# Cross-attention scores: two 128-row products per head, with the low context projected per head under the high one, in place of three 96-row products over both heads

## The chip, the core and the metric

The kernel runs on one core of one Trainium2 chip. TensorE (PE, with its weight loads shown apart as PEld), VectorE (DVE), ScalarE (ACT), GpSimd (POOL) and SyncE (SP, which here only issues transfers) run side by side and wait for each other through semaphores. The metric is the device time of one launch in microseconds.

## The reference, cut to what matters

```
h = layernorm(x, g1, b1);  x = attention(h, h, wq1, wk1, wv1, wo1) + bo1 + x
h = layernorm(x, g2, b2);  x = attention(h, ctx, wq2, wk2, wv2, wo2) + bo2 + x
h = layernorm(x, g3, b3);  a, gate = split(h @ w_ff1 + b_ff1)
out = (a * gelu(gate)) @ w_ff2 + b_ff2 + x

attention: q = x @ wq, k = cond @ wk, v = cond @ wv, 16 heads of 64
           softmax(q k^T / 8) v, then @ wo
```

All in f32. x is 8 x 256 x 128 (batch, queries, width), ctx is 8 x 1601 x 96 (batch, context rows, width).

## The kernel before, in words

Nothing is done per head on the keys: `wq` and `wk` of a head are multiplied once (the tiles `a` and, for the context, `a2`), so that a query is projected straight into the 96 dimensions of the context, and the context itself is the key. Values are folded with `wo` in the same way (`bm`). To keep f32 precision every operand is held as two f32r parts, high and low, and a product is made of three: high by high, high by low, low by high.

The work is a self-attention stage (SELF), a cross-attention stage (CROSS) and the feed-forward. CROSS, some three quarters of the time, is 8 batches of 8 **pairs** of heads. One pair has 2 x 256 query columns, side by side (512), and the 1601 context rows in 13 **tiles** of 128 keys (the last one 65). A pair is 13 **steps**. In step t TensorE's program has, in this order: the scores of tile t+3 (so step 10 begins the next pair), extra work of that step, and the values of tile t.

- `scores` (L1327 to L1329): three products of 512 columns into one of three PSUM banks: `ct_hi` x `q_hi`, `ct_hi` x `q_lo`, `ct_lo` x `q_hi`. The key part is the stationary operand (96 rows), the query part streams. A 97th row, ones in `ct_hi` and minus the row maximum in `q_hi`, subtracts the maximum in the first product.
- ScalarE takes two exponentials of each tile from the bank (L693 to `p_32`, L694 to `p_hi`), VectorE makes `p_lo` (L967), and `values` are three products of 512 columns (L1353, L1354, L1356). A score bank is written again three tiles later, after its exponentials.
- Extras: step 0 projects the queries of the pair after next (`queries`, L1115 to L1117, six products of 256 columns; ScalarE copies `q_hi` at L616, VectorE makes `q_lo` at L932). Steps 1 to 12 hold 16 `maxima` products of 400 columns for the pair after next (L1300, weights `q_hi`), two of them in steps 3, 6, 9 and 12, which VectorE reduces (L948). Step 2 has the output products of the pair before (L1260), step 3 their scaling on ScalarE (L660). In the sixth pair of a batch steps 5, 7, 9 and 11 transpose the next batch's context (L1128), which ScalarE and VectorE split into `ct_hi` and `ct_lo`.
- SP issues, per pair, one small transfer into `p_lo` after the last tile's exponentials (L470) and four that put the maxima of the pair after next into row 96 of `q_hi` (L456); per batch three for `cn_end` (L438 to L440) and three that load the context (L430 to L432).

A function `plan` lays the steps out by rule; each engine's program walks the same plan, so the order on an engine is fixed by it.

Of the kernel before, what the change touches and what calls it, by code (L numbers as in the profile page):

```python
# [121 lines left out]
def build(nc, x, ctx, w, out):  # L122
# [4 lines left out]
    SKP = CT * P  # L127

# [9 lines left out]
    with ExitStack() as stack:  # L138
# [6 lines left out]
        def sem(name):  # L145
# [22 lines left out]
        a_hi = sb("a_hi", [P, H, P], F32R)  # L168
        a_lo = sb("a_lo", [P, H, P], F32R)
        a2_hi = sb("a2_hi", [P, H, DC], F32R)  # L170
# [8 lines left out]
        ct_lo = sb("ct_lo", [DC + 1, 2, SKP], F32R)  # L179
# [16 lines left out]
        w1_hi = sb("w1_hi", [P, 2 * sh.FF], F32R)  # L196
        w1_lo = sb("w1_lo", [P, 2 * sh.FF], F32R)
        w2 = sb("w2", [P, FC, D])

# [27 lines left out]
        wt2_ready, wt2_dve, wt2_act, a2_ready, a2_hi_done, a2_lo_done, b_made, b_copied = (  # L227
            sem(n) for n in ("wt2_ready", "wt2_dve", "wt2_act", "a2_ready", "a2_hi_done", "a2_lo_done",
                             "b_made", "b_copied"))
# [4 lines left out]
        for st in STAGES:  # L234
            S[st.name] = {n: sem(f"{st.name}_{n}") for n in (
                "scores_ready", "exp_done", "plo_done", "pv_done", "q_ready", "qhi_done", "qlo_done",
                "mx_ready", "mx_read", "quarter_ready", "negm_ready", "u_copied", "out_ready", "rden_made",
                "out_read", "half_added", "pair_added", "batch_added", "zhi_done", "zlo_done", "chi_done", "vhi_done",
                "vlo_done", "prow_in", "ctx_ready", "ctx_read") + LN}
# [30 lines left out]
        def mx_count(st, pr):  # L270
# [7 lines left out]
        SELF_FIRST = {0: ("wt", 0), 1: ("wt", 1), 2: ("wt", 2), 4: ("wt", 3), 5: ("a", 0), 6: ("a", 1), 7: ("ctx", 0)}  # L278
        SELF_LAST = {0: ("ctx", 1), 1: ("ctx", 2), 2: ("ctx", 3), 3: ("cz", None)}
        CROSS_FIRST = {(0, 1): ("wt", 4), (0, 3): ("wt", 5), (0, 5): ("b", 4), (0, 7): ("b", 5), (0, 9): ("b", 6),  # L280
                       (0, 11): ("b", 7), (1, 6): ("a", 2), (1, 8): ("a", 3)}
# [24 lines left out]
        def plan(st, pr, last):  # L306
# [7 lines left out]
            if st is SELF:  # L314
# [16 lines left out]
                if first and pr.hp in SELF_FIRST:  # L331
                    steps[1].append(SELF_FIRST[pr.hp])
                if last:
                    if pr.hp in SELF_LAST:
                        steps[1].append(SELF_LAST[pr.hp])
                    if pr.hp == 4:
                        steps[0].append(("cq", (C0, prep_ps)))
                    for t in range(st.nt):
# [16 lines left out]
            if first:  # L355
                for k in range(CT):
                    if (pr.hp, k) in CROSS_FIRST:
                        steps[k].append(CROSS_FIRST[pr.hp, k])
            if prep:
                steps[4].append(("z", None))  # L360
                for k in range(4):
                    steps[5 + 2 * k].append(("prep", k))
            return steps, nxt
# [6 lines left out]


# [27 lines left out]

        def wt2_bank(i):  # L400
            return prep_ps if i < 4 else o_ps

        def a2_bank(i):
            return prep_ps if i < 2 else o_ps
# [37 lines left out]
        def mrows(sp, st):  # L442
            s = S[st.name]

            def row(pr):
# [6 lines left out]
                for j in range(4):  # L452
                    if st is CROSS and isinstance(pr.g, int) and pr.g == 0:

                        sp.wait_ge(s["quarter_ready"], j + 1)
                    sp.dma_start(q_hi[AUG:AUG + 1, q, j * P:(j + 1) * P].bitcast(F32),  # L456
                                 negm[:, q, j:j + 1].bitcast(F32)).then_inc(s["mrow_in"][q], 16)

            def body(pr, last):
                if st is CROSS and pr.hp == 0 and not last:  # L460

                    sp.wait_ge(s["vlo_done"], (pr.b + 1) * len(SPLITS))
                    sp.wait_ge(s["ctx_ready"], (pr.b + 1) * 4)
                    load_context(sp, pr.b + 1)
                if st is CROSS:
                    if pr.hp == NP_ - 1 and not last:
                        load_end(sp, pr.b + 1, (pr.bs + 1) % 2)
                    k = st.slot(pr.hp, CT - 1)
                    sp.wait_ge(s["exp_done"], (pr.g + 1) * CT)
                    sp.dma_start(p_lo[sh.CLAST:sh.CLAST + LEFT, k, :].bitcast(F32),  # L470
                                 p_hi[TWICE:sh.CLAST, k, :].bitcast(F32)).then_inc(s["prow_in"], 16)
                nxt = pr.next(st.ahead, last)
# [3 lines left out]
            if st is CROSS:  # L476
                load_end(sp, 0, 0)
            for pr in ahead_pairs(st):
# [7 lines left out]
            else:  # L486

                sp.wait_ge(wt2_ready, 2)
# [35 lines left out]

        @block.gpsimd
        def _(pool):
# [8 lines left out]
            def add_pairs(st):  # L535
# [3 lines left out]
                def body(pr, last):  # L539
                    if st is SELF and 4 <= pr.g < 4 + len(SPLITS):  # L540
                        split_context(pool, 0, 0, pr.g - 4)
                    if st is CROSS and not last and 1 <= pr.hp <= len(SPLITS):

                        pool.wait_ge(s["pv_done"], pr.b * (NP_ * CT))
                        split_context(pool, pr.b + 1, (pr.bs + 1) % 2, pr.hp - 1)
# [44 lines left out]
            g.memset(ct_hi[AUG:AUG + 1].bitcast(F32), 1.0).then_inc(ones_set, 1)  # L590
            pool.wait_ge(ones_set, 1)
            g.memset(cn_hi[:, :, :, DC:DC + 2].bitcast(F32), 1.0).then_inc(ones_set, 1)
# [21 lines left out]
        def _(act):  # L614
# [20 lines left out]
            def wt2_copy(i):  # L635
                if i >= 4:
                    act.wait_ge(wt2_ready, i + 1)
                    copy(wt[:, i // 2, 4 * (i % 2):4 * (i % 2) + 4, 0:DC],
                         bank_view(wt2_bank(i), DC)).then_inc(wt2_act, 1)

            def a2_high(i):
                if i >= 2:
                    k = A_ORDER[i]
                    act.wait_ge(a2_ready, i + 1)
                    copy(heads(a2_hi, k % 2, k // 2, DC), bank_view(a2_bank(i), DC)).then_inc(a2_hi_done, 1)
# [27 lines left out]
            def queries(st, pr, bank):  # L673
# [3 lines left out]
                copy(q_hi[0:st.qrows, pr.hp % st.nq, :], bank[0:st.qrows, :]).then_inc(s["qhi_done"], 1)  # L677

            def attention(st):
# [17 lines left out]
                def body(pr, last):  # L697
                    steps, nxt = plan(st, pr, last)
                    for t in range(st.nt):
# [5 lines left out]
                        for what, arg in steps[t]:  # L705
# [8 lines left out]
                            if what == "wt":  # L714
                                wt2_copy(arg)
                            if what == "a":
                                a2_high(arg)
# [818 lines left out]
```

## Time and profile before

| | us |
|---|---|
| median of 3 runs (1865.18 to 1867.51) | 1867.18 |
| the profiled execution, its own time | 1865.91 |
| its span from first to last instruction | 1863.7 |
| PE busy | 1841.4 (99%) |
| DVE busy | 1456.8 (78%) |
| ACT busy | 1324.2 (71%) |
| SELF until 354.9, start of CROSS until 377, CROSS until 1815, feed-forward after | |

The page gives each engine's busy time as a share of the span; matmul ends are modelled and overlap the next start, so the cost of a matmul on TensorE is read from start to start in the timeline, not from its mean duration. The chain of waits follows the last instruction back to what released it at each step.

### The profile page before, as it was taken

What the parts mean: (1) busy time and instruction counts of PE and PEld (TensorE: products, weight loads), DVE (VectorE), ACT (ScalarE), POOL (GpSimd) and SP (SyncE); (2) the same over time, 40 slices, a digit from 0 to 9 for tenths busy, and PEclk for the clock granted to TensorE, in tenths of its full rate; (3) what the DMA queues carried; (4) which work ended last, traced back from release to release, by engine and by line L of the source; (5) the groups of instructions that cost most, each with busy time, mean ns of one, the idle gap of its engine ahead of it and who ended that gap; (6) DMA issues with size and microseconds to landing.
All of it is one profiled execution on the core that took longest, in us unless ns stands there. A gap on an engine that the chain in (4) does not pass through costs nothing.

```text
span 1863.7 us, 27816 instructions
## 1 busy us (share of the span) xinstructions
PE 1841.4 (99%) x9372; PEld 1516.1 (81%) x9372; DVE 1456.8 (78%) x2894; ACT 1324.2 (71%) x2784; POOL 321.7 (17%) x391
## 2 busy tenths in 40 slices
PE   7999999999999999999999999999999999999998
PEld 6888888778888888888888888888888888888877
DVE  5777777778878887888787878788888888878865
ACT  3788888767777777777777777777777776777773
POOL 1433333301110111111011101110111011101011
PEclk9999999999999999999999999999999999999999
DMA  5000000010000000000000000000000000000000
GB/s 126 1 2 2 1 2 2 2 32 1 1 2 15 1 1 16 1 1 1 16 1 1 1 16 1 1 1 16 1 1 1 16 1 1 2 1 1 1 1 24
DMA packets 99053, 14.88 MB, mean 8 GB/s; under 512 B 90912, under 2 KB 97952, under 8 KB 98912
## 3 DMA queue, kind: packets, MB, share of 16 engines
q1 hardware_dynamic: 96304, 12.76, 4.5%
q8 instruction: 76, 1.25, 0.3%
q10 hardware_dynamic: 2608, 0.34, 0.2%
q14 instruction: 65, 0.53, 0.1%
HBM read 11.08 MB, written 1.05 MB: 7 GB/s over the span
## 4 chain that ended last, share of the span: by engine, by line
PE 97%; DVE 1%; DMA 1%; ACT 0%; issue 0%; SPq 0%; POOL 0%; ACTq 0%; DVEq 0%
PE bank L1327 12%; PE bank L1328 12%; PE bank L1329 12%; PE bank L1353 11%; PE bank L1356 11%; PE bank L1354 11%; PE bank L1300 10%; PE bank L1260 6%; PE bank L1115 2%; PE bank L1116 2%; PE bank L1117 2%; PE bank L1296 2%; PE bank L1347 1%; PE bank L1343 1%; PE bank L1500 1%; PE bank L1128 1%
## 5 line engine op out<-in xcount | busy, mean ns | idle before, releaser
L693 ACT ACTIVATE p<-bank 128x512 f32<-128x512 f32 x960 | 581.7, 606 | 266.0 <-PE bank L1329 265.8
L948 DVE TENSOR_REDUCE mxp<-bank 128x1 f32<-128x400 f32 (+1 forms) x1024 | 561.6, 570 | 189.7 <-PE bank L1300 170.7
L967 DVE TENSOR_TENSOR p_lo<-p,p_hi 128x512 fp32r<-128x512 f32 (+1 forms) x960 | 676.1, 705 | 13.7 <-ACT p_hi L694 12.7
L694 ACT ACTIVATE p_hi<-bank 128x512 fp32r<-128x512 f32 x960 | 582.3, 607 | 0.0
L1327 PE MATMUL bank<-q_hi,ct_hi 97*128 97x512 f32 x832 | 329.6, 396 | 2.3 <-DMA q_hi<-negm 2.3
L1328 PE MATMUL bank<-q_lo,ct_hi 96*128 96x512 f32 x832 | 329.5, 396 | 0.0
L1329 PE MATMUL bank<-q_hi,ct_lo 96*128 96x512 f32 x832 | 329.0, 395 | 0.0
L1300 PE MATMUL bank<-ct_hi,q_hi 96*128 96x400 f32 (+1 forms) x1024 | 311.7, 347 | 1.6 <-DVE mxp L948 1.3
L1353 PE MATMUL bank<-p_hi,cn_hi 128*97 128x512 f32 x768 | 312.5, 407 | 0.0
L1356 PE MATMUL bank<-p_lo,cn_hi 128*97 128x512 f32 x768 | 302.9, 394 | 0.5 <-DVE p_lo L967 0.5
L1354 PE MATMUL bank<-p_hi,cn_lo 128*97 128x512 f32 x768 | 301.6, 393 | 0.0
L568 POOL TENSOR_TENSOR o_sum<-o_sb,o_sum 128x256 f32<-128x256 f32 x112 | 86.5, 772 | 1130.2 <-ACT o_sb L660 1130.2
L1300 PEld LDWEIGHTS bank<-ct_hi,q_hi 96*128 96x128 f32 x1024 | 192.4, 188 | 48.6 <-DVE mxp L948 3.7
L1327 PEld LDWEIGHTS bank<-q_hi,ct_hi 97*128 97x128 f32 x832 | 156.6, 188 | 59.8 <-DMA q_hi<-negm 3.0
L1328 PEld LDWEIGHTS bank<-q_lo,ct_hi 96*128 96x128 f32 x832 | 158.2, 190 | 36.7
L1329 PEld LDWEIGHTS bank<-q_hi,ct_lo 96*128 96x128 f32 x832 | 158.3, 190 | 36.3
L1356 PEld LDWEIGHTS bank<-p_lo,cn_hi 128*97 128x97 f32 x768 | 124.6, 162 | 53.9 <-DVE p_lo L967 0.9
L660 ACT ACTIVATE o_sb<-bank,rden 128x128 f32<-128x128 f32 x512 | 145.8, 372 | 30.4 <-DVE rden L901 30.2
L932 DVE TENSOR_TENSOR q_lo<-bank,q_hi 128x512 fp32r<-128x512 f32 (+1 forms) x128 | 88.1, 688 | 85.7 <-ACT q_hi L616 85.6
L616 ACT ACTIVATE u_sb<-bank 128x512 f32<-128x512 f32 (+1 forms) x128 | 78.8, 616 | 93.8 <-PE bank L1347 82.0
L1353 PEld LDWEIGHTS bank<-p_hi,cn_hi 128*97 128x97 f32 x768 | 125.0, 163 | 20.4 <-ACT u_sb L616 0.8
L1260 PEld LDWEIGHTS bank<-bm,u_sb 128*128 128x128 f32 (+1 forms) x1024 | 133.8, 191 | 7.9
(117 smaller groups left out, 2033.8 us busy)
## 6 DMA issues: line engine op xcount, KB each, us to landing
q_hi<-negm SPq DMA_DIRECT2D x512, 0.5 KB, 2.0
craw<-in_ctx SPq DMA_DIRECT2D x8, 576.0 KB
raw<-in_L_xattn_wq SPq DMA_DIRECT2D x2, 512.0 KB, 4.6
wo<-in_L_xattn_wo SPq DMA_DIRECT2D x2, 512.0 KB, 9.4
p_lo<-p_hi SPq DMA_DIRECT2D x64, 4.0 KB
out<-xs SPq DMA_DIRECT2D x4, 256.0 KB, 2.3
xs<-in_x SPq DMA_DIRECT2D x1, 896.0 KB, 16.0
raw<-in_L_xattn_wk SPq DMA_DIRECT2D x1, 512.0 KB, 6.5
```

Source lines behind the costliest of these rows:

```text
L693: nc.scalar.activation(p_32[0:kr, k, :], s_ps[bank][0:kr, :], ACT.Exp, scale=SCALE)
L694: nc.scalar.activation(p_hi[0:kr, k, :], s_ps[bank][0:kr, :], ACT.Exp, scale=SCALE).then_inc(s["exp_done"], 1)
L948: v.tensor_reduce(mxp[:, k, n // 4, n % 4:n % 4 + 1], mx[n % len(mx)][:, 0:MXW[n % 4]], AX.X, ALU.max).then_inc(s["mx_read"], 1)
L967: v.tensor_tensor(out=p_lo[0:kr, k, :], in0=p_32[0:kr, k, :], in1=p_hi[0:kr, k, :].bitcast(F32), op=ALU.subtract).then_inc(s["plo_done"], 1)
L1260: ins = mm(bank[:, j * (D + 2):(j + 1) * (D + 2)], u_sb[0:st.drows, hp % 2, c:c + P], bm[0:st.drows, h, :], start=True, stop=True)
L1300: ins = mm(mx[n % len(mx)][:, 0:xw], q_hi[0:DC, k, c:c + P], ct_hi[0:DC, kp, x0:x0 + xw], start=True, stop=True)
L1327: mm(dst, kh, q_hi[0:r, k, :], start=True, stop=False)
L1328: mm(dst, kh[0:st.qrows], q_lo[0:st.qrows, k, :], start=False, stop=False)
L1329: mm(dst, kl, q_hi[0:st.qrows, k, :], start=False, stop=True).then_inc(s["scores_ready"], 1)
L1353: mm(dst, vh, p_hi[0:kr, k, :], start=t == 0, stop=False)
L1354: mm(dst, vl, p_hi[0:kr, k, :], start=False, stop=False)
L1356: mm(dst, vh, p_lo[0:kr, k, :], start=False, stop=t == st.nt - 1).then_inc(s["pv_done"], 1)
```

## The change

The context rows of a tile become a stationary operand of 128 rows: rows 0 to 95 are the high part, and rows 96 to 127 are 32 rows of `kap`, the low part of the context projected by the head's own `wk` (64 rows per head, so each head has two such operands: with the first and with the last 32 of them). The moving operand gets matching rows: the first 32 dimensions of the plain projected query under `q_hi` (by 32 more columns in `a2_hi`), the last 32 under `q_lo` (by a product of their own, `query_rest`). A tile is then, for each head, two products of 256 columns: operand one with `q_hi`, operand two with `q_lo`; four per tile. Since row 96 is taken, the maximum comes from a product of its own (`ones0` with row 96 of `ct_hi`, 512 columns) for tiles 0 to 2 of a pair only: the tiles after that add onto the bank, and the stationary operand holds the difference of a context row and the one three tiles before.

Per pair this adds four `kap` products on TensorE (384, 512, 384, 384 columns, steps 5 to 8) with a copy on ScalarE each, one `query_rest` product (step 10) with two copies, and eight transfers that put the 32-row pieces of `kap` into the four stationary operands of the next pair (four for tiles 0 to 6, after the second copy; four for the others). Per batch POOL makes the differences, and the seventh pair transposes them (13 more transposes); ScalarE and VectorE split these, while the first context's low part is gone. Eight transfers per batch copy the high parts into the four operands. The preparation of `a2` and of the first batch moves wholly into the first four batches of SELF.

```diff
+        a_both = sb("a_both", [P, 2, H, P], F32R)
+        a2_hi = sb("a2_hi", [P, H, P], F32R)
+        x_new = sb("x_new", [P, 2, SKP], F32R)
+        x_stat = [x_old[:, 0], x_old[:, 1], x_new[:, 0], x_new[:, 1]]
...
+            after = pr.next(1, last)
+            if after:
+                for k in range(4):
+                    steps[(1 if pr.g == 0 else 5) + k].append(("kap", (after, k)))
...
+            if nxt:
+                steps[10].append(("qr", (nxt, m_ps)))
...
+            def kap_rows(pr, n):
+
+                sp.wait_ge(kap_done, 4 * pr.g + 2 * n + 2)
+                if pr.g > 0:
+                    sp.wait_ge(s["scores_ready"], (pr.g - 1) * CT + (7, CT)[n])
+                for i in range(4):
+                    sp.dma_start(x_stat[i][DC:P, KAP_IN[n]].bitcast(F32),
+                                 kap[QROWS * i:QROWS * i + QROWS, KAP_IN[n]].bitcast(F32)).then_inc(kap_in[n], 16)
...
+            def kap_copy(pr, n, bank):
+
+                act.wait_ge(kap_ready, 4 * pr.g + n + 1)
+                copy(kap[:, dcols(n)], bank[:, 0:dwidth(n)]).then_inc(kap_done, 1)
...
+            def kap_fill(pr, n, bank):
...
+                pe.wait_ge(kap_done, 4 * pr.g + n)
+                mm(bank[:, 0:dwidth(n)], wk_r[:, pr.hp * P:(pr.hp + 1) * P], dk_lo[0:DC, dcols(n)],
+                   start=True, stop=True).then_inc(kap_ready, 1)
...
-                    mm(dst, kh, q_hi[0:r, k, :], start=True, stop=False)
-                    mm(dst, kh[0:st.qrows], q_lo[0:st.qrows, k, :], start=False, stop=False)
-                    mm(dst, kl, q_hi[0:st.qrows, k, :], start=False, stop=True).then_inc(s["scores_ready"], 1)
...
+                    if t in (0, 7):
+                        pe.wait_ge(kap_in[t // 7], 16 * KAP_DMAS * (pr.g + 1))
...
+                    if t < NSB:
+
+                        mm(dst[:], ones0[:], ct_hi[:, kp, m_row(pr)], start=True, stop=False)
+
+                    for part, q in enumerate((q_hi, q_lo)):
+                        for hh in range(PAIR):
+                            h = slice(hh * SQ, hh * SQ + SQ)
+                            ins = mm(dst[:, h], x_stat[2 * hh + part][:, c], q[:, k, h], start=False, stop=(part, hh) == (1, 1),
+                                     skip_group_check=t >= NSB)
+                    ins.then_inc(s["scores_ready"], 1)
```

On TensorE, from step 10 of a pair in the middle of CROSS (the next pair's tile 0, here with three products) to the values of the same step, before:

```order
L1327 MATMUL bank<-q_hi,ct_hi 128x512 [waits cross_exp_done,cross_qlo_done,cross_mrow_in0]
L1328 MATMUL bank<-q_lo,ct_hi 128x512
L1329 MATMUL bank<-q_hi,ct_lo 128x512
L1300 MATMUL bank<-ct_hi,q_hi 128x402 [waits cross_mx_read]
L1353 MATMUL bank<-p_hi,cn_hi 97x512 [waits cross_exp_done]
```

The same place after the change (L1510 is the score product, L1505 the one with the maximum, L1471 a maxima product, L1291 `query_rest`, L1536 the first value product; `kap_in0` counts the four transfers for tiles 0 to 6):

```order
L1505 MATMUL bank<-ct_hi,ones 128x512 [waits qr_done,cross_exp_done,kap_in0,cross_qlo_done,cross_mrow_in0]
L1510 MATMUL bank<-q_hi,a_both 128x256
L1510 MATMUL bank<-q_hi,x_new 128x256
L1510 MATMUL bank<-q_lo,a_both 128x256
L1510 MATMUL bank<-q_lo,x_new 128x256
L1471 MATMUL bank<-ct_hi,q_hi 128x402 [waits cross_mx_read]
L1291 MATMUL bank<-zt_hi,wq_r 64x256 [waits cross_qlo_done,kap_done]
L1536 MATMUL bank<-p_hi,cn_hi 97x512 [waits cross_exp_done]
```

Three products of 512 columns became one of 512 and four of 256, one product of 256 columns came in behind the maxima, and the first of them waits for transfers that did not exist. Four steps earlier, in step 6, TensorE has after the change (L1279 is a `kap` product):

```order
L1510 MATMUL bank<-q_hi,a_both 128x256 [waits cross_exp_done]
L1510 MATMUL bank<-q_hi,x_new 128x256
L1510 MATMUL bank<-q_lo,a_both 128x256
L1510 MATMUL bank<-q_lo,x_new 128x256
L1471 MATMUL bank<-ct_hi,q_hi 128x400 [waits cross_mx_read] x2
L1279 MATMUL bank<-w,wk_r 128x512 [waits kap_done]
L1536 MATMUL bank<-p_hi,cn_hi 97x512 [waits cross_exp_done]
```

The `kap` product stands behind the step's maxima and ahead of its values; the transfers that step 10 waits for can start only after its copy.

## Rows read from the trace of the kernel before

**Rows 1.** The page: busy time by engine, and the chain's shares by engine.
```profile
PE 1841.4 (99%) x9372; PEld 1516.1 (81%) x9372; DVE 1456.8 (78%) x2894; ACT 1324.2 (71%) x2784; POOL 321.7 (17%) x391
...
PE 97%; DVE 1%; DMA 1%; ACT 0%; issue 0%; SPq 0%; POOL 0%; ACTq 0%; DVEq 0%
```
**Rows 2.** Busy time in CROSS and in one pair: PE, PEld, DVE, ACT, POOL, clock, DMA.
```profile
377.00:1815.25 1438.25, 1436.93 (x6895) 1161.69 (x6894) 1157.70 (x2219) 1021.96 (x2063) 187.90 (x220) 1.00 0.03 5
...
1008.12:1030.58 22.46, 22.46 (x109) 18.20 (x108) 17.86 (x34) 15.98 (x32) 3.46 (x4) 1.00 0.02 1
```
**Rows 3.** Timeline of TensorE from step 0 of that pair: start, duration, instruction.
```profile
1007.88 0.39 PE L1347 MATMUL bank<-p_lo,cn_end 67*97 67x512 f32 x1
1008.12 0.39 PE L1327 MATMUL bank<-q_hi,ct_hi 97*128 97x512 f32 x1
...
1008.82 0.28 PE L1115 MATMUL bank<-zt_hi,a_hi 128*96 128x256 f32 x1
...
1009.52 0.40 PE L1353 MATMUL bank<-p_hi,cn_hi 128*97 128x512 f32 x1
...
1010.22 0.39 PE L1327 MATMUL bank<-q_hi,ct_hi 97*128 97x512 f32 x1
...
1010.69 0.19 PEld L1300 LDWEIGHTS bank<-ct_hi,q_hi 96*128 96x128 f32 x1
1010.93 0.34 PE L1300 MATMUL bank<-ct_hi,q_hi 96*128 96x402 f32 x1
...
1011.11 0.40 PE L1353 MATMUL bank<-p_hi,cn_hi 128*97 128x512 f32 x1
```
**Rows 4.** Timeline of TensorE in SELF: six products of 256 columns, 128-column weights.
```profile
202.90 0.28 PE L1115 MATMUL bank<-zt_hi,a_hi 128*128 128x256 f32 x1
...
203.60 0.39 PE L1353 MATMUL bank<-p_hi,zn_hi 128*128 128x512 f32 x1
```
**Rows 5.** Groups by shape: products and a weight load.
```profile
L1327 PE MATMUL bank<-q_hi,ct_hi 97*128 97x512 f32 x832 | 329.6, 396 | 2.3 <-DMA q_hi<-negm 2.3
...
L1327 PEld LDWEIGHTS bank<-q_hi,ct_hi 97*128 97x128 f32 x832 | 156.6, 188 | 59.8 <-DMA q_hi<-negm 3.0
...
L1128 PE MATMUL bank<-ident,craw 128*96 128x128 f32 x104 | 16.6, 272 | 0.0
```
**Rows 6.** Timeline: four context transposes, merged.
```profile
1044.97 0.60 PE L1128 MATMUL bank<-ident,craw 128*96 128x128 f32 x4
```
**Rows 7.** Timeline of ScalarE from step 0 of that pair.
```profile
1008.31 0.60 ACT L616 ACTIVATE u_sb<-bank 97x512 f32<-97x512 f32 x1 [1.32 <-PE bank L1347]
1008.81 0.59 ACT L693 ACTIVATE p<-bank 128x512 f32<-128x512 f32 x1
1009.29 0.60 ACT L694 ACTIVATE p_hi<-bank 128x512 fp32r<-128x512 f32 x1
1009.76 0.61 ACT L616 ACTIVATE q_hi<-bank 96x512 fp32r<-96x512 f32 x1
```
**Rows 8.** Groups of ScalarE by shape.
```profile
L616 ACT ACTIVATE u_sb<-bank 97x512 f32<-97x512 f32 x64 | 38.2, 597 | 82.0 <-PE bank L1347 82.0
...
L616 ACT ACTIVATE zt_hi<-bank 128x256 fp32r<-128x256 f32 x16 | 6.5, 404 | 7.6 <-PE bank L1246 7.6
...
L616 ACT ACTIVATE wt<-bank 128x384 f32<-128x384 f32 x2 | 1.0, 494 | 2.6 <-PE bank L1192 2.6
```
**Rows 9.** SP's transfers: issue time ns (min, median, max); time to landing; bandwidth in one microsecond.
```profile
L470 SPq DMA_DIRECT2D p_lo<-p_hi x64: 624/629/696, 387.3 to 1813.1; - x64
...
L438 SPq DMA_DIRECT2D cn_end<-cn_hi x8: 876/884/944, 339.9 to 1624.5; - x8
...
DMA to landing us min/median/max: 1.9/2.0/3.8
...
386.00:387.00 1.00, 1.00 (x6) 0.78 (x5) 0.71 (x2) 0.99 (x3) 0.00 (x0) 1.00 1.01 341
```
**Rows 10.** Who waited for whom: total us, times, longest.
```profile
ACT p L693 <- PE bank L1329: 265.8, 501, 1.8
...
DVE mxp L948 <- PE bank L1300: 170.7, 393, 1.6
```

More of the change, by code:

```diff
@@ L362, in plan @@
                     steps[5 + 2 * k].append(("prep", k))
+            if pr.hp + st.ahead == NP_ and not last:
+                for k in range(4):
+                    steps[6 + 2 * k].append(("dprep", k))
             return steps, nxt
@@ L463, in body @@
                     sp.wait_ge(s["ctx_ready"], (pr.b + 1) * 4)
+                    sp.wait_ge(d_ready, (pr.b + 1) * 4)
                     load_context(sp, pr.b + 1)
                 if st is CROSS:
-                    if pr.hp == NP_ - 1 and not last:
+                    after = pr.next(1, last)
+                    new = pr.hp == NP_ - 1 and not last
+                    if new:
                         load_end(sp, pr.b + 1, (pr.bs + 1) % 2)
+                        d_rows(pr.b + 1, 0)
+                        d_rows(pr.b + 1, 1)
+                    if after:
+                        kap_rows(after, 0)
+                    if new:
+                        d_rows(pr.b + 1, 2)
                     k = st.slot(pr.hp, CT - 1)
@@ L477, in mrows @@
                 load_end(sp, 0, 0)
+                sp.wait_ge(S["self"]["q_ready"], B * NP_)
+                for n in range(4):
+                    d_rows(0, n)
+                for n in range(2):
+                    kap_rows(C0, n)
             for pr in ahead_pairs(st):
@@ L541, in body @@
                         split_context(pool, 0, 0, pr.g - 4)
[L542 removed]
+                    if st is SELF and pr.g == 4 + len(SPLITS) + 4:
+                        difference_context(pool, 0)
+                    if st is CROSS and not last and 1 <= pr.hp <= 5:
                         pool.wait_ge(s["pv_done"], pr.b * (NP_ * CT))
[L545 removed]
+                        for n in (pr.hp - 1,) if pr.hp < 5 else (4, 5):
+                            split_context(pool, pr.b + 1, (pr.bs + 1) % 2, n)
+                        if pr.hp == 5:
+                            difference_context(pool, pr.b + 1)
                     if not last and pr.hp == 0:
@@ L675, in queries @@
                 act.wait_ge(s["q_ready"], pr.g + 1)
-                copy(q_hi[0:st.qrows, pr.hp % st.nq, :], bank[0:st.qrows, :]).then_inc(s["qhi_done"], 1)
+                copy(q_hi[:, pr.hp % st.nq, :], bank[:]).then_inc(s["qhi_done"], 1)
             def attention(st):
@@ L721, in body @@
                                 context_group(arg, 0, 0, prep_ps)
+                            if what == "d":
+                                d_high(arg, 0, prep_ps)
+                            if what == "dprep":
+                                d_high(arg, pr.b + 1, o_ps)
+                            if what == "kap" and st is SELF:
+                                kap_copy(C0, arg, prep_ps)
+                            if what == "kap" and st is CROSS:
+                                kap_copy(*arg, m_ps)
+                            if what == "qr":
+                                query_rest(*arg)
                             if what == "cz":
@@ L1372, in body @@
                                 context_group(arg, pr.b + 1, (pr.bs + 1) % 2, o_ps)
+                            if what == "dprep":
+                                if arg == 0:
+                                    pe.wait_ge(s["out_read"], pr.g)
+                                d_group(arg, pr.b + 1, o_ps)
+                            if what == "kap" and st is CROSS:
+                                kap_fill(*arg, m_ps)
+                            if what == "qr":
+                                query_rest(*arg)
                             if what == "q":
                                 if st is SELF:
-                                    prep_copied(pr, last)
+                                    prep_copied(pr)
                                     if isinstance(pr.g, int) and pr.g == 0:
@@ L1392, in body @@
                                 wt_fill(arg)
-                            if what in ("wt", "a") and st is CROSS:
-                                wt2_fill(arg) if what == "wt" else a2_fill(arg)
-                            if what in ("wt", "a", "ctx", "cz") and st is SELF:
+                            if what in ("wt", "a", "ctx", "wr", "d", "kap", "cz") and st is SELF:
                                 after.append((what, arg))
```

293 lines of the change are left out of this document (191 added, 102 removed), and 3 rows, old and new, of the table SELF_PREP.

## The prediction

> **What bounds the kernel now.** I read the page's busy times first, then its chain of waits [rows 1]: TensorE is busy for 99% of the span and holds 97% of the chain, so the end comes later or earlier by whatever TensorE's own stream gains or loses. Next the busy times by stretch [rows 2]: from 377 to 1815 us TensorE is idle for 1.3 of 1438 us, at the full granted clock (1.00, the 2.4 GHz level), and one pair of heads takes 22.46 us with DVE busy 17.86 and ACT 15.98 of them. The waits [rows 10] say the same from the other side: ACT's first exponential waits for a score product 501 times, DVE's maxima wait for their product 393 times, and TensorE waits for neither. Last the timeline of a pair, for what each product costs TensorE. Durations in it overlap (a 512-column product lasts 396 ns in [rows 5]), so I take starts. Three score products and the next start: 1008.12 to 1008.82, 0.233 us each. Six products of 256 columns: 1008.82 to 1009.52, 0.117 each. One maxima product of 402 columns: 1010.93 to 1011.11, 0.18 [rows 3]. Four transposes, by (0.60 - 0.27) / 3: 0.11 each [rows 6, 5]. TensorE's time follows the streamed columns here.
>
> **What the change removes and adds on TensorE.** A tile's scores go from 3 x 0.233 = 0.70 us to 4 x 0.117 = 0.467 us. The four need a new weight load each, of 128 columns. That such loads hide under 256 streamed columns is in SELF: six products with 128-column weights run from 202.90 to 203.60, again 0.117 each [rows 4], though a load by itself is shown as 188 ns [rows 5].
>
> - Scores: 832 tiles x -0.233 = -194 us.
> - The maximum's own product, three a pair: 192 x 0.233 = +45 us.
> - `kap`, four a pair, 384 columns priced near the 402 of [rows 3] at 0.177: 64 x (0.233 + 3 x 0.177) = +49 us.
> - `query_rest`: 64 x 0.117 = +7.5 us.
> - Transposes of the differences: 13 x 8 x 0.11 = +11 us.
> - The preparation that moves from CROSS into SELF is the same work on the same engine and stands between products of a TensorE-bound stage in both places; two new products of 512 columns there add 0.5 us.
>
> Sum: -81 us, and in a pair 22.46 - 13 x 0.233 + 0.70 + 0.76 + 0.12 = 21.0 us.
>
> A rule of the Trainium skill speaks against this: "TensorE: Matmul & The Clock Gate", Part 3, The mechanism, says that a weight load overlaps with running products only when it targets another row group, and all of these fill the rows. By it each of the 1448 added loads would be paid. Rows 3 and 4 do not bear it out: with a load of 188 ns paid, a 256-column product could not start every 0.117 us.
>
> **What is late next.** I walk the new pair step by step with these prices: scores 0.467 (0.70 in steps 10 to 12), maxima 0.18 or 0.36, values 0.70.
>
> *The first maxima of step 1.* Their weights are `q_hi`. ACT makes it in a chain from the previous pair's last value product (start 1007.88): `u_sb` at 1008.31, two exponentials, `q_hi` from 1009.76 to 1010.37 [rows 7], which is 2.25 us after the start of step 0. The product stands at 1010.93, 2.81 us after it, so there is room now. After the change TensorE gets there at 0.467 + 0.70 + 0.70 + 0.467 = 2.33 us, while the product starts 0.24 after its load (1010.69 to 1010.93 [rows 3]) and so at 2.25 + 0.03 + 0.24 = 2.52 at the earliest. Late by 0.19 us in 63 pairs: +12 us. From below this costs 0, if TensorE is held elsewhere in the pair and ACT is ahead; from above 0.4, if ACT arrives a copy late: 25 us.
>
> *The transfers for tile 0.* In step 6 the second `kap` product starts 0.467 + 0.36 = 0.83 us into the step; ACT starts 0.43 us after the start of the product that it waits for (1007.88 to 1008.31 [rows 3, 7]) and copies 512 columns in 0.60 [rows 8]: done at 1.86. Steps 6 to 9 take 1.76 + 1.52 + 1.52 + 1.53 = 6.33 us, so step 10, where the next pair's tile 0 waits, is 4.47 us after that copy. SP then issues four transfers. An issue takes 0.63 us for 2 rows and 0.88 for 65 rows; these have 32 rows, and I take 0.70. A small transfer lands 2.0 us after its issue, and 115 KB at the 341 GB/s of one microsecond adds 0.34 [rows 9]. The last of four lands after 3 x 0.70 + 2.34 = 4.44 us: on the edge. At 0.63 it has 0.24 us to spare, at 0.88 it is 0.51 late, +32 us over 63 pairs. I put +6 us for a mean of 0.1. The trace of before shows no transfer of this shape, so the floor is 0 and the ceiling is a rival below.
>
> *Batch boundaries.* In a batch's last pair SP also issues eight transfers of the high parts (2.6 MB, 7.5 us at 341 GB/s), most of them ahead of those for tile 0; the differences are split in the pair before, with ACT and DVE a step behind. I put 0.7 us for each of 7 boundaries, +5 us (0 to 15). At the start of CROSS 16 transfers go ahead of the first maxima rows; these can be issued during the last SELF pairs, and I count nothing.
>
> *ACT and DVE.* ACT gets 0.60 + 3 x 0.494 for `kap` and two copies of 256 columns, 0.40 each as `zt_hi` [rows 8]: 2.9 us more, 18.9 of about 21.2 in a pair (89%). DVE's splits only change place: 17.9 of 21.2 (84%). The exponentials run two tiles ahead of the values and a score bank comes back after three, more than 4 us, so I count 0. If this cover is gone, TensorE goes at ACT's pace in steps 5 to 8: the first rival.
>
> **Sum.** 1865.9 (the profiled execution; its span is 1863.7, and 2.2 lie around it) - 81 + 12 + 6 + 5 = 1808 us. That execution is 1.3 us under the median of the runs, 0.07%; I leave it so. About 0.2% is what a measurement of this kernel can tell from no change, some 4 us.
>
> **Rivals.**
>
> 1. *ACT sets the pace in steps 5 to 8 (faster, but half of the gain is gone).* There ACT has two exponentials and a copy in each step, 0.50 + 0.59 + 0.49 to 0.60 from its starts and durations [rows 7, 8], 1.6 to 1.7 us, against 1.52 to 1.76 on TensorE, and each copy can start only when TensorE has come to that step, each `kap` product only when the last copy is done. For it: nothing lets ACT catch up before step 9. Against it: the 265.8 us in which ACT waits for scores now [rows 10]. At 0.12 us a step lost, 0.5 a pair: +31 us, 1839.
> 2. *The transfers for tile 0 come late by more than the pair has gained (slower).* Place: the first product of step 10. Price: the time past 4.47 us. The longest landing of a small transfer is 3.8 us [rows 9]; with it the fourth lands at 2.1 + 3.8 + 0.34 = 6.24, 1.77 late in 63 pairs, +112 us in place of the +6: 1914. The new kernel is slower from 0.95 us late ((81 - 12 - 5 - 4) / 63), that is from a landing 5.4 us after the copy. For it: four issues in a row on one engine, eight a pair where there were none, SP's other waits ahead of them. Against it: the median landing is at the shortest (1.9 to 2.0), and DMA engines are busy for 3% of CROSS [rows 2].
> 3. *Loads are paid after all (slower).* 1448 added loads x 0.188 = +272 us, some 2080. This is what the skill's rule above would make; rows 3 and 4 speak against it, and the only new thing would be that the four operands lie in two tensors.
> 4. *The change does little.* The gaps together happen to equal the gain, +59 us on the forecast, within 4 us of before.
>
> **Chances.** Forecast 0.58 (its own range 1786 to 1826: from no late wait at all, -81 with the profiled time, to the upper ends of the first and third together), rival 1 0.24 (1826 to 1855), rival 2 0.12, rival 3 0.02, rival 4 0.04. The range 1785 to 1850 holds the forecast and most of rival 1 and leaves out rivals 2 to 4. Faster: 0.58 + 0.24 = 0.82; within 0.2%: 0.04; slower: 0.14.
>
> **What would show it.** In the new profile the 256-column score products start every 0.117 us, and a middle step without extras takes about 1.35 us (1.53 with two maxima); a middle pair takes 21.0 to 21.4 us. The product with the maximum (L1505) shows little idle time put down to a transfer, the first maxima product some 0.2 us a pair put down to ACT's `q_hi`. ACT is near 90% busy in CROSS, DVE near 84%, the chain still above 90% TensorE. I am wrong if starts of score products are further apart than 0.13 us, if L1505 waits for `kap` transfers by more than 0.5 us a pair, or if TensorE's idle time in CROSS is above some 45 us.

## The result and the profile after

The changed kernel takes 1832.65 us (median of four runs, 1831.32 to 1834.35) against 1867.35 of the kernel before (1865.18 to 1868.57, four runs): a ratio of 0.9813, 95% interval 0.9801 to 0.9824. It is 34.7 us faster where 59 were forecast. The profiled execution took 1834.35 us with a span of 1832.5. The page, to be held against [rows 1]: busy time by engine, and the chain's shares.

```profile
PE 1785.9 (97%) x10824; PEld 1551.3 (85%) x10824; DVE 1444.7 (79%) x2903; ACT 1465.9 (80%) x3196; POOL 358.1 (20%) x424
...
PE 92%; SPq 3%; DVE 2%; DMA 1%; ACT 1%; issue 1%; POOL 0%; ACTq 0%; DVEq 0%
```

TensorE still paces the program, but its share of the chain fell from 97 to 92%, and SyncE's queue, with none of it before, has 3%. That is the first sign that something stands outside TensorE's own stream.

The steady pair is as forecast. The timeline of TensorE around step 0 of the pair shown in [rows 3]; the first six lines are step 12 of the pair before, which scores tile 2 of this pair, and the last two are in step 1:

```profile
1007.89 0.39 PE L1505 MATMUL bank<-ct_hi,ones 97*128 97x512 f32 x1
1008.12 0.28 PE L1510 MATMUL bank<-q_hi,a_both 128*128 128x256 f32 x1
1008.24 0.28 PE L1510 MATMUL bank<-q_hi,x_new 128*128 128x256 f32 x1
1008.36 0.28 PE L1510 MATMUL bank<-q_lo,a_both 128*128 128x256 f32 x1
1008.47 0.28 PE L1510 MATMUL bank<-q_lo,x_new 128*128 128x256 f32 x1
1008.59 0.53 PE L1471 MATMUL bank<-ct_hi,q_hi 96*128 96x400 f32 x2
...
1011.77 0.41 PE L1471 MATMUL bank<-ct_hi,q_hi 96*128 96x402 f32 x1
1012.02 0.40 PE L1536 MATMUL bank<-p_hi,cn_hi 128*97 128x512 f32 x1
```

Four score products take 1008.12 to 1008.59, 0.47 us; step 0 begins at 1009.42, and the first maxima product of step 1 takes 0.25 to the next start, not 0.18. ScalarE's copy of a pair's values (`u_sb`) comes once a pair and so marks pairs; here are two pairs of the second batch, the first of them the batch's third:

```profile
618.16 0.60 ACT L717 ACTIVATE u_sb<-bank 97x512 f32<-97x512 f32 x1 [0.98 <-PE bank L1530]
640.27 0.60 ACT L717 ACTIVATE u_sb<-bank 97x512 f32<-97x512 f32 x1 [0.97 <-PE bank L1530]
661.47 0.60 ACT L717 ACTIVATE u_sb<-bank 97x512 f32<-97x512 f32 x1 [0.98 <-PE bank L1530]
```

The second pair takes 21.20 us, 1.26 less than the 22.46 of [rows 2]; 64 times 1.26 is 81 us. The third pair of the batch takes 22.11. With all 64 marks the programs compare by stretch like this (us; "even" is what 1.26 a pair would give):

| stretch | before | after | difference | even |
|---|---|---|---|---|
| to the last mark of SELF | 354.30 | 362.60 | +8.3 | 0 |
| first batch of CROSS | 201.43 | 213.12 | +11.7 | -10.1 |
| batches 2 to 7, mean of one | 181.35 | 174.03 | -7.3 | -10.1 |
| last batch | 171.62 | 162.82 | -8.8 | -10.1 |
| after the last mark | 48.24 | 49.81 | +1.6 | 0 |

So the first batch gives away 22 us, SELF 8, a later batch 2.8 each, and the rest 3. By the starts on TensorE 3.8 us of SELF are preparation that stood in CROSS before, and 3.9 are new. The waits name the largest piece (who waited for whom: total us, times, longest):

```profile
ACT p L801 <- PE bank L1510: 18.2, 45, 4.3
...
PE bank L1505 <- DMA x_new<-wt: 16.5, 7, 8.1
```

(`kap` lies in the memory of the tile `wt`, and the profile calls it so; `a_both` and `x_new` hold the stationary operands. Pairs of CROSS that have a number here are counted from 0.) TensorE waits 16.5 us for the projected rows, in seven places, and not a little in each pair. ScalarE's waits for scores have gone from 265.8 [rows 10] to 18.2. The two longest of the seven on TensorE's timeline, with two value products after the first:

```profile
402.87 0.77 PE L1505 MATMUL bank<-ct_hi,ones 97*128 97x512 f32 x1 [8.05 <-DMA x_new<-wt]
...
404.83 0.63 PE L1536 MATMUL bank<-p_hi,cn_hi 128*97 128x512 f32 x1
405.26 0.63 PE L1537 MATMUL bank<-p_hi,cn_lo 128*97 128x512 f32 x1
...
433.49 0.77 PE L1505 MATMUL bank<-ct_hi,ones 97*128 97x512 f32 x1 [5.02 <-DMA x_new<-wt]
```

And SyncE's queue ahead of the first:

```profile
390.79 2.41 SPq L503 DMA_DIRECT2D ct_hi<-negm  x4
393.24 0.59 SPq L572 DMA_DIRECT2D raw<-in_L_xattn_w_ff  x1
...
397.58 1.21 SPq L511 DMA_DIRECT2D a_both<-wt  x2
398.83 1.24 SPq L511 DMA_DIRECT2D x_new<-wt  x2
```

The last copy by ScalarE that these rows need:

```profile
379.18 0.60 ACT L717 ACTIVATE wt<-bank 128x512 fp32r<-128x512 f32 x1 [0.61 <-PE bank L1279]
```

It was done at 379.8. SyncE issued the transfers at 397.58, because before them in its program stood the rows of maxima of pair 1. In the first batch these maxima are caught up during pair 0 and came at 390.8. Five weight and context loads followed, then the projected rows. The same picture stands at 426.70 (rows of maxima of pair 2) and 429.25, and smaller at pair 3 (451.90 and 454.79). At pair 4 it is another: SyncE issued these rows as soon as ScalarE's copy was there (476.51), but one issue took 1.88 us. The issues of SyncE into `x_new` (ns: min, median, max):

```profile
L511 SPq DMA_DIRECT2D x_new<-wt x256: 513/592/1879, 360.3 to 1764.2; - x128
```

Two later pairs stop for the same reason, 0.55 us at 1026.47 and 0.60 at 1267.73. The four waits of the first batch are 8.05 + 5.02 + 1.21 + 0.70 = 15.0 us, 14.3 of them behind other work of SyncE. The start of CROSS lost as well. Its first product on TensorE, after the change and before it:

```profile
368.06 0.80 PE L1505 MATMUL bank<-ct_hi,ones 97*128 97x512 f32 x1 [3.89 <-DMA ct_hi<-negm]
...
357.33 0.50 PE L1327 MATMUL bank<-q_hi,ct_hi 97*128 97x512 f32 x1 [1.47 <-DMA q_hi<-negm]
```

SyncE issued the 16 new transfers from 350.39 to 364.03 and the maxima of pair 0, the last of which VectorE had by 362.7, from 364.08 to 366.61.

After the wait of 8.05 us the products of 512 columns start 0.43 us apart, not 0.233: TensorE comes back at the lower of its clocks. The busy times in that stretch (PE, PEld, DVE, ACT, POOL, granted clock, DMA):

```profile
402.00:408.00 6.00, 5.13 (x18) 4.20 (x19) 1.28 (x3) 1.83 (x4) 0.00 (x0) 0.53 0.29 68
```

A clock of 0.53 of full speed is almost all at the 1.2 GHz level.

### The profile page after: what moved, and what is told of

The parts are those of the page before. It is cut to its first block, busy times and chain, and to the rows that moved or that the text cites. A ratio compares the mean times of both kernels' runs of the same rounds, so it can differ in the third digit from the quotient of the medians.

```text
span 1832.5 us, 32352 instructions
## 1 busy us (share of the span) xinstructions
PE 1785.9 (97%) x10824; PEld 1551.3 (85%) x10824; DVE 1444.7 (79%) x2903; ACT 1465.9 (80%) x3196; POOL 358.1 (20%) x424
## 3 DMA queue, kind: packets, MB, share of 16 engines
q1 hardware_dynamic: 134192, 87.77, 21.2%
HBM read 11.08 MB, written 1.05 MB: 7 GB/s over the span
## 4 chain that ended last, share of the span: by engine, by line
PE 92%; SPq 3%; DVE 2%; DMA 1%; ACT 1%; issue 1%; POOL 0%; ACTq 0%; DVEq 0%
PE bank L1510 21%; PE bank L1536 11%; PE bank L1539 11%; PE bank L1537 11%; PE bank L1471 10%; PE bank L1427 6%; PE bank L1505 3%; PE bank L1279 3%; PE bank L1467 2%; PE bank L1450 2%; PE bank L1448 2%; PE bank L1491 2%; PE bank L1449 2%; PE bank L1492 2%; PE bank L1493 2%; SPq L511 1%
## 5 line engine op out<-in xcount | busy, mean ns | idle before, releaser
L801 ACT ACTIVATE p<-bank 128x512 f32<-128x512 f32 x960 | 588.0, 613 | 20.5 <-PE bank L1510 18.2
L1471 PE MATMUL bank<-ct_hi,q_hi 96*128 96x400 f32 (+1 forms) x1024 | 320.4, 354 | 6.3 <-DVE mxp L1069 5.9
L1536 PE MATMUL bank<-p_hi,cn_hi 128*97 128x512 f32 x768 | 313.9, 409 | 0.4 <-ACT u_sb L717 0.4
L1510 PE MATMUL bank<-q_lo,a_both 128*128 128x256 f32 x832 | 234.8, 282 | 0.0
L1510 PE MATMUL bank<-q_hi,x_new 128*128 128x256 f32 x832 | 234.7, 282 | 0.0
L1510 PE MATMUL bank<-q_hi,a_both 128*128 128x256 f32 x832 | 234.6, 282 | 0.0
L1510 PE MATMUL bank<-q_lo,x_new 128*128 128x256 f32 x832 | 234.4, 282 | 0.0
L1510 PEld LDWEIGHTS bank<-q_hi,a_both 128*128 128x128 f32 x832 | 157.9, 190 | 51.8
L1510 PEld LDWEIGHTS bank<-q_hi,x_new 128*128 128x128 f32 x832 | 157.9, 190 | 37.0
L1471 PEld LDWEIGHTS bank<-ct_hi,q_hi 96*128 96x128 f32 x1024 | 176.5, 189 | 12.0 <-DVE mxp L1069 9.9
L717 ACT ACTIVATE wt<-bank 128x384 fp32r<-128x384 f32 (+2 forms) x259 | 134.7, 520 | 59.3 <-PE bank L1279 47.1
L1510 PEld LDWEIGHTS bank<-q_lo,a_both 128*128 128x128 f32 x832 | 157.6, 189 | 0.0
L1510 PEld LDWEIGHTS bank<-q_lo,x_new 128*128 128x128 f32 x832 | 157.4, 189 | 0.0
```

Source lines behind the costliest of these rows:

```text
L717: return nc.scalar.activation(dst, src, ACT.Copy)
L801: nc.scalar.activation(p_32[0:kr, k, :], s_ps[bank][0:kr, :], ACT.Exp, scale=SCALE)
L1471: ins = mm(mx[n % len(mx)][:, 0:xw], q_hi[0:DC, k, c:c + P], ct_hi[0:DC, kp, x0:x0 + xw], start=True, stop=True)
L1510: ins = mm(dst[:, h], x_stat[2 * hh + part][:, c], q[:, k, h], start=False, stop=(part, hh) == (1, 1), skip_group_check=t >= NSB)
L1536: mm(dst, vh, p_hi[0:kr, k, :], start=t == 0, stop=False)
```

## Experiments

**The order of SyncE's queue.** The projected rows of the next pair's first half go out ahead of the wait for maxima, for pairs 1 to 4 of CROSS.

```
 for pr in ahead_pairs(st):
+    if st is CROSS and pr.g == 1:
+        kap_rows(pr, 0)
     row(pr)
...
-    if after:
+    if after and pr.g > 3:
         kap_rows(after, 0)
...
+if st is CROSS and pr.g < 3:
+    kap_rows(nxt, 0)
 if nxt:
     row(nxt)
```

> The order of SyncE's transfers alone is changed, and only for the first four pairs of CROSS: the projected rows of the next pair's first half go out ahead of the wait for that pair's (or a later pair's) maxima, not behind it. Theory A: the products at the start of pairs 1 to 4 waited 15.0 us (8.05, 5.02, 1.21, 0.70) only because SyncE stood before a wait for maxima with finished rows queued behind it, and some 4 us more because TensorE then ran at the lower of its clocks. It expects 1813 to 1818 us against 1832.65 of the changed kernel, no wait of the 256-column score products over 1 us in the first batch, and no stretch of half clock at 402 and 433 us. Theory B: the transfers themselves are slow there, or TensorE is held by the maxima that are caught up in these pairs, so a new wait takes the old one's place: 1829 to 1835 us.

Measured: 1824.81 us, ratio to before 0.977 (0.9754 to 0.9786). That is 7.8 us less, neither theory. Lines after the edit are up to four higher here. On TensorE, pair 1 now starts without a wait and at the full clock, but a new wait has come in pairs 2, 3 and 4 (2.15, 1.84, 2.56 us):

```profile
395.80 0.50 PE L1509 MATMUL bank<-ct_hi,ones 97*128 97x512 f32 x1
...
421.75 0.50 PE L1509 MATMUL bank<-ct_hi,ones 97*128 97x512 f32 x1 [2.15 <-DMA ct_hi<-negm]
...
447.28 0.50 PE L1509 MATMUL bank<-ct_hi,ones 97*128 97x512 f32 x1 [1.84 <-DMA ct_hi<-negm]
```

For pair 3, VectorE had the maxima before SyncE sent them. VectorE's last step on them, on its timeline:

```profile
439.33 0.17 DVE L1083 TENSOR_REDUCE negm<-mxp 128x4 fp32r<-128x16 f32 x1
```

SyncE's queue at that time, where the maxima come last:

```profile
440.59 1.14 SPq L511 DMA_DIRECT2D a_both<-wt  x2
441.77 1.23 SPq L511 DMA_DIRECT2D x_new<-wt  x2
443.36 2.46 SPq L503 DMA_DIRECT2D ct_hi<-negm  x4
```

So the cause found is right and the cure was half wrong: with pair 1 freed, the maxima of pair 3 were ready at 439.5, ahead of ScalarE's second copy in pair 2 (439.96 for 0.60 us), for which the rows must wait. Now these stood in front of finished maxima. For pairs 3 and 4 whichever came second in the queue was late. For pair 2 it was VectorE: the queue was free when its maxima were done at 417.8.

**No transfers of the projected rows.** The wait and the transfers are left out from pair 1 on (`if pr.g > 0: return` in `kap_rows`).

> Left out: the transfers of the projected low context into the stationary operands for every pair but the first (pair 0's rows stay in all), and with them TensorE's waits for these transfers; products and copies stay. Theory A (in the other 59 pairs the transfers, eight a pair, are hidden) expects the time of the kernel with the transfers reordered within 4 us, 1811 to 1818 us. Theory B (they cost something all along, through SyncE's order or TensorE's waits) expects over 0.15 us in each of the 59 pairs on top: under 1806 us.

Measured: 1814.13 us, ratio 0.9714 (0.9699 to 0.9728). It lies in theory A's range, but 10.7 us below the reordered kernel, which theory A put within 4: that kernel still lost time to the order of its queue, so it was not the one to compare with. Steady pairs, by ScalarE's marks:

```profile
580.69 0.60 ACT L717 ACTIVATE u_sb<-bank 97x512 f32<-97x512 f32 x1 [0.98 <-PE bank L1530]
601.92 0.60 ACT L717 ACTIVATE u_sb<-bank 97x512 f32<-97x512 f32 x1 [0.98 <-PE bank L1530]
```

21.23 us without the transfers, 21.20 with them. In a steady pair eight transfers of 96 to 112 KB are free. By the marks of the profiled executions batches 2 to 7 are together 2.5 us shorter without them, and the first batch is 16.5 us shorter (196.6). Pair 2 still waits 2.15 us for its maxima here, with the queue empty: VectorE is busy for 10.9 of the 11 us from 407 to 418, and in the pairs that catch up, its maxima are a limit of their own.

**No projection at all.** In addition the four `kap` products and copies are left out from pair 1 on (`if after:` around them becomes `if False:`).

> Left out, beside the transfers: the four products a pair that project the low context and ScalarE's four copies of them, for every pair but the first. Theory A (TensorE's columns set the pace: 63 pairs of 1664 columns at the measured 0.2335 us for 512, 47.8 us) expects 46 to 50 us below the kernel without the transfers, 1763 to 1770 us if that one takes 1813 to 1818. Theory B (ScalarE paces steps 5 to 8, where its copies of 0.5 us lie) expects more than 60 us below it. Theory C (the products lay in TensorE's waits) expects under 30 us.

Measured: 1768.76 us, ratio 0.9468 (0.9454 to 0.9483): 45.4 us below the kernel without transfers. That is just under theory A's 46 to 50, and the time lies in its 1763 to 1770. Two marks:

```profile
638.43 0.60 ACT L717 ACTIVATE u_sb<-bank 97x512 f32<-97x512 f32 x1 [0.98 <-PE bank L1530]
658.91 0.60 ACT L717 ACTIVATE u_sb<-bank 97x512 f32<-97x512 f32 x1 [0.98 <-PE bank L1530]
```

20.48 a pair, 0.75 less; the columns' price is 0.76. ScalarE lost 2.1 us of work a pair with these copies and the pair gained no more than TensorE's columns, so ScalarE did not set the pace in steps 5 to 8.

**The maximum in every tile.** The differences are undone and each tile opens its bank with the product of 512 columns.

```
-if t < NSB:
+if True:
     mm(dst[:], ones0[:], ct_hi[:, kp, m_row(pr)], start=True, stop=False)
```

> One part of the change undone, with the same result: no differences of tiles; every tile opens its bank with the product of 512 columns that spreads the maxima, and adds its own context to it. POOL's four subtractions a batch are gone too. That is 10 more products in each of 64 pairs. Theory A (each costs its columns on the path: 640 x 0.2335 us = 149 us) expects 1975 to 1985 us. Theory B (ScalarE, 90% busy in CROSS, sets part of the pace already, so part of the saving was never had) expects under 1955 us.

Measured: 1969.41 us, ratio 1.0549 (1.0533 to 1.0565), 136.8 us above the changed kernel: between the theories, nearer to A. The marks of steady pairs:

```profile
661.53 0.60 ACT L713 ACTIVATE u_sb<-bank 97x512 f32<-97x512 f32 x1 [0.98 <-PE bank L1523]
685.06 0.60 ACT L713 ACTIVATE u_sb<-bank 97x512 f32<-97x512 f32 x1 [0.98 <-PE bank L1523]
```

23.53 us, 2.33 more, and ten products of 0.2335 are 2.335: in a steady pair all of it is on the path. What lacks of 149 us lies elsewhere: the third pair of a batch takes 23.6 here, as its neighbours do, so its stop of 0.9 us is gone under the longer pair, and the first batch grew by less. Opening the bank once for every few tiles is thus what makes the change pay; with a maximum in each tile the kernel would be 5.5% slower than before.

**VectorE in the third pair.** The normalisation of the next batch's rows goes from step 1 of the third pair to step 7 of the fourth.

```
-if t == 1 and pr.hp == 2 and not last:
+if (pr.hp, t) == ((2, 1) if st is SELF else (3, 7)) and not last:
     ln_rows(...)
```

What stands there in the changed kernel, on VectorE's timeline:

```profile
620.87 0.41 DVE L1030 TENSOR_TENSOR xs<-o_sum,xs 128x256 f32<-128x256 f32 x1
...
622.28 1.08 DVE L1001 TENSOR_SCALAR z<-xs,mv,rstd 128x128 f32<-128x128 f32 x2
623.41 1.05 DVE L1088 TENSOR_TENSOR p_lo<-p,p_hi 128x512 fp32r<-128x512 f32 x1
```

On TensorE's timeline, the product that waits for the maxima behind these:

```profile
625.00 0.45 PE L1471 MATMUL bank<-ct_hi,q_hi 96*128 96x400 f32 x1 [0.68 <-DVE mxp L1069]
```

> In CROSS VectorE's normalisation of the next batch's rows (1.08 us) is moved from step 1 of the third pair, where the batch's residual sum and the share of GpSimd's split of the context already lie, to step 7 of the fourth. Nothing else is changed. In six batches the third pair takes 22.13 us where its neighbours take 21.2, with a stop of TensorE of 0.67 us for VectorE's maxima. Theory A (the sum of VectorE's work in that place is too long, and any one piece moved away ends it) expects 6 x 0.93 = 5.6 us less, 1826 to 1829 us. Theory B (the stop comes from VectorE and GpSimd at one port, or it goes with the piece to the fourth pair) expects 1831 to 1834 us.

Measured: 1827.37 us, ratio 0.9784 (0.9771 to 0.9798), 5.3 us less, in theory A's range. The third pair, by its marks:

```profile
616.39 0.60 ACT L717 ACTIVATE u_sb<-bank 97x512 f32<-97x512 f32 x1 [0.98 <-PE bank L1530]
637.59 0.60 ACT L717 ACTIVATE u_sb<-bank 97x512 f32<-97x512 f32 x1 [0.98 <-PE bank L1530]
```

21.20, no longer 22.11. VectorE's slowest `p_lo` in that pair:

```profile
620.51 1.22 DVE L1088 TENSOR_TENSOR p_lo<-p,p_hi 128x512 fp32r<-128x512 f32 x1
```

It still takes 1.22 us beside GpSimd's work, and TensorE no longer stops: this work beside GpSimd does not make the stop by itself. Whether any other piece moved away would end it too was not tried. In the kernel before, the third pair took 22.51 beside 22.46: the same work on VectorE was there and fitted.

**Half of the score products.** Left out to see how far ScalarE and VectorE stand behind TensorE: `for part, q in enumerate((q_hi,))` in place of both parts.

> Left out: in CROSS the two of a tile's four 256-column score products that take the low part of the queries (1664 products). Theory A (TensorE sets the pace alone and would do so still) expects 832 x 0.2375 = 198 us less than the changed kernel, 1630 to 1645 us. Theory B (ScalarE with 17.9 and VectorE with 17.8 to 18.4 us of work in a pair of 21.2 stand close behind, and cannot keep to 18.1) expects pairs of 18.9 us or more and 1680 us or more; between the two, what is lost tells how much of a gain on TensorE the other two engines still let through.

Measured: 1733.96 us, ratio 0.9284 (0.9271 to 0.9297): 98.7 us less, half of theory A's 198; the numbers are theory B's. One steady pair's two marks:

```profile
647.16 0.60 ACT L717 ACTIVATE u_sb<-bank 97x512 f32<-97x512 f32 x1 [0.50 <-PE bank L1530]
666.50 0.60 ACT L717 ACTIVATE u_sb<-bank 97x512 f32<-97x512 f32 x1 [0.51 <-PE bank L1530]
```

The busy times of such a pair (columns as above):

```profile
643.00:662.30 19.30, 18.70 (x103) 15.28 (x103) 17.40 (x34) 17.60 (x39) 3.79 (x4) 1.00 0.21 46
```

The pair stops at 19.3 us, 1.9 below 21.2, with 3.09 taken off TensorE. ScalarE works 17.6 of the 19.3 and VectorE 17.4, so both are close, but theory B's reason is only part of it. TensorE stops in two places of this pair, and one of them is the transfers:

```profile
649.27 0.45 PE L1471 MATMUL bank<-ct_hi,q_hi 96*128 96x402 f32 x1 [0.27 <-ACT q_hi L717]
...
662.10 0.47 PE L1505 MATMUL bank<-ct_hi,ones 97*128 97x512 f32 x1 [0.34 <-DMA x_new<-wt]
```

Taken from start to start, the first maxima product of step 1 with the product ahead of it takes 0.84 us in place of 0.37 in the changed kernel, and the first product of tile 0 with the one ahead of it 1.03 in place of 0.47; two maxima products in step 6 take 0.55 in place of 0.37. That is the 1.2 us that are missing to 18.1. ScalarE's second copy of `kap` ends at 657.80, TensorE could begin tile 0 at 661.6, 3.8 us later, and the four transfers need 4.1. Who waited for whom in the whole run:

```profile
PE bank L1505 <- DMA x_new<-wt: 33.9, 48, 9.1
```

Whoever shortens TensorE's stream further gets about 1.9 us a pair, and meets these transfers and the way to `q_hi` over ScalarE.

**All together.** The queue with pairs 1 and 2 reordered only, the maxima of pair 0 sent ahead of the second half of its rows, and the later normalisation (its edit as above). A wait on TensorE is added, which keeps the second half of pair 0's `kap` until it has been sent.

```
-if after:
+if after and pr.g > 1:
     kap_rows(after, 0)
...
+if st is CROSS and pr.g == 0:
+    kap_rows(nxt, 0)
 if nxt:
     row(nxt)
...
-for n in range(2):
-    kap_rows(C0, n)
+kap_rows(C0, 0)
 for pr in ahead_pairs(st):
+    if st is CROSS and pr.g == 1:
+        kap_rows(C0, 1)
+        kap_rows(pr, 0)
     row(pr)
...
+if pr.g == 1 and n == 2:
+    pe.wait_ge(kap_in[1], 16 * KAP_DMAS)
```

> Transfers in another order in the first three pairs, and the later normalisation, together: the maxima of pair 0 go out ahead of the second half of its projected rows; pairs 1 and 2 get the projected rows of their first half ahead of their maxima; pairs 3 and 4 get their maxima first again, since putting them behind the rows made products wait 1.84 and 2.56 us for maxima that VectorE had done 4 us before. Theory A (order on one queue was all that stood in the way, besides VectorE's pace in the pairs that catch up) expects 1824.8 of the first reordered kernel less 2 to 4 for pairs 3 and 4, less 2 at the start of CROSS, less 5 for the normalisation: 1811 to 1817 us. Theory B (what the queue gives back, VectorE's maxima or the next transfer takes) expects 1818 to 1823 us.

Measured: 1812.02 us (1810.15 to 1812.83), ratio to before 0.9702 (0.9688 to 0.9715), which beats both kernels and lies in theory A's range. The chain by engine:

```profile
PE 96%; DVE 1%; DMA 1%; ACT 1%; SPq 1%; issue 0%; POOL 0%; ACTq 0%; DVEq 0%
```

The first product of CROSS waits 2.17 us. The two largest waits after it in the first batch, on TensorE's timeline:

```profile
419.10 0.79 PE L1511 MATMUL bank<-ct_hi,ones 97*128 97x512 f32 x1 [2.14 <-DMA ct_hi<-negm]
...
444.02 0.47 PE L1511 MATMUL bank<-ct_hi,ones 97*128 97x512 f32 x1 [1.38 <-DMA x_new<-wt]
```

The first batch takes 196.0 us in place of 213.1. A pair that is faster needs both its rows and its maxima within some 5 us of one queue, and VectorE's catching up holds pair 2: of what theory B named, these 3.5 us are left. Whether a second queue would free them was not tried.

## Why the prediction was right, and where it was not

- *The number.* 1832.65 lies above the forecast's own range (1786 to 1826) and in the band of rival 1 (1826 to 1855), whose mechanism was not at work. The steady pair came as worked out; that the time is inside 1785 to 1850 is in part luck, since the range was wide enough for a loss that I had counted as nothing. None of my three signs of being wrong came either: score products start 0.12 apart, L1505 waits 0.26 us a pair on average (16.5 in 63 pairs), and TensorE is idle for 23.6 us from 377 us to the end of CROSS. They were means, and the loss stood in one batch. The ends 1786 and 1826 also go with the runs' median of 1867.2, not with the profiled 1865.9 that the text names, and leave out the second term of the sum.
- *Scores, 0.467 a tile.* Right in kind: the four products stand in 0.47 to 0.48 us with weight loads of 128 columns hidden. 0.1175 to 0.12 apart against 0.117 makes at most 0.01 a tile, 8 us in all.
- *The rule of the Trainium skill.* Loads of 188 ns are not in the spacing. "TensorE: Matmul & The Clock Gate", Part 3, The mechanism, lists that loads overlap only into another row group, though its first paragraph also names a background weight buffer. The "only" is not borne out by products that fill all rows and start 0.118 us apart.
- *Maximum's product and `kap`.* Right: a measured 0.233 and 0.75 us a pair against 0.233 each and 0.76.
- *First maxima of step 1.* Right in place, too dear: 0.25 us to the next start where 0.18 is free, 0.07 a pair, 4 us and not 12. ScalarE's copy of `q_hi` came where my sum had it (2.26 us after the start of step 0, the median of 62 pairs; 2.25 forecast). Too dear was the 0.24 us between load and product: in [rows 3] it is the 0.233 of the 512-column product that was still streaming. Here the load starts at 1011.73 and the next product at 1012.02, 0.29 us where I had 0.24 + 0.18.
- *The transfers for tile 0.* The mechanism held in the steady pairs with room: an issue takes 0.59 us, the next starts some 0.63 after it, and 112 KB land a median of 2.2 after their issue, so the fourth lands 3 x 0.63 + 2.2 = 4.1 us after the first issue, where 4.47 are free, and taking them all out gives nothing there. My 0.70 an issue was the high side. What the sum had no term for is a single issue of 1.5 to 1.9 us: it cost 0.55 to 0.70 us in three pairs.
- *The step that failed: "At the start of CROSS 16 transfers go ahead of the first maxima rows; these can be issued during the last SELF pairs, and I count nothing", and with it "SP then issues four transfers" at once after the copy.* I priced each transfer from the moment its data were there. In the first batch SyncE was then standing before a wait for maxima that are caught up late, or still issuing. The price: 14.3 us of waits in pairs 1 to 3, the lower clock after the two long ones, and 3.89 us at the first product of CROSS where it was 1.47; the 16 transfers were not out before 364.03. Reordering the queue brings back 7.8 us, removing the transfers 18.5, the last kernel 20.6 (5.3 of it by the normalisation), so the cause is shown.
- *VectorE, "DVE's splits only change place", counted 0.* Its mean was right (17.8 busy of 21.2, 84%), but in the third pair of a batch the work lies dense, and a pair 1.26 us shorter no longer covered it: 0.9 us in six batches, 5.3 us measured. VectorE is busy for 19.3 of 22.1 us there (619.0 to 641.1). Its `p_lo` took 1.05 us there beside GpSimd's work and 0.68 elsewhere. The Trainium skill, "GPSIMD Engine Reference", Specifications, has the two engines share the way into SBUF when VectorE reads two operands there, as here; the rows agree. With the normalisation moved, `p_lo` is as slow and nothing stops, so the sharing alone is not the cause; which part of the 0.9 us it is was not tried.
- *Rival 1, ScalarE paces steps 5 to 8:* no. It is busy 17.9 us of a pair of 21.2 (84%; I said 89, from whole durations, though each of its instructions overlaps the next start by 0.1 us [rows 7]), and the projection cost its columns only. Its 18.2 us of waits for scores show how little room is left. With half of the scores the pair stops at 19.3 us, in part for its `q_hi`.
- *Rival 2, transfers late in every pair:* not in every pair, but its place was the loss: 16.5 us in seven places, 14.3 of them behind "SP's other waits", which it names. With half of the scores these waits stand in 48 pairs.
- *Batches.* Beside the third pair 1.9 us of the 2.8 a batch remain; 1.4 for the differences' transposes and 0.7 for the boundary were in the sum.

What stays open: of the 8.3 us by which SELF grew, 7.7 are a reading of the starts on TensorE, not an experiment. Preparation that moved takes 3.8. Of the 3.9 that are new, the first pair's `kap` products and the transposes take 2.2, as in the sum, and the two products of 512 columns 1.7, in four starts 0.43 apart, where the sum had 0.5.

## What to carry to other kernels

A transfer is ready when its data are there and when everything ahead of it on its queue has been issued; walk the queue of the first, irregular round, not only the steady one. When TensorE's stream gets shorter, look for the densest stretch of the other engines, not for their mean: a share of 84% hid a stop of 0.9 us. Two things needed at the same moment should go out in the order in which they become ready, and that order can turn around when the pair before gets faster.

## What the chip showed besides

- After idling 8.05 us TensorE came back at the 1.2 GHz level and stayed there for some 5 us (granted clock 0.53 from 402 to 408 us), after 5.02 us likewise (0.56 from 433 to 439), and even 2.15 us in the reordered kernel brought it down (0.57 from 422 to 426). The longest such wait cost about 2 us more than its length: from its first product to the next wait, pair 1 took 25.6 us (402.87 to 428.47), and 23.8 with the wait gone (395.80 to 419.60).
- Moving 112 KB from one place in SBUF to another took 2.2 us from issue to landing, hardly more than the 2.0 of a row of 0.5 KB. Per issue, KB each and median us to landing:

```profile
a_both<-wt SPq DMA_DIRECT2D x128, 112.0 KB, 2.2
...
ct_hi<-negm SPq DMA_DIRECT2D x256, 0.5 KB, 2.0
```
